# A half that opens with two pieces' sums, and count banks copied in pairs, in an embedding-bag kernel

### What is the reference?

```python
# idx (512, 16, 20), emb (16, 12500, 64), W0 (1024, 512), W1 (512, 256), W2 (256, 1)
pooled = jax.vmap(lambda w, i: w[i].mean(axis=1), in_axes=(0, 1), out_axes=1)(emb, idx)
cat = pooled.reshape(B, -1)
h = jax.nn.relu(cat @ W0 + b0)
h = jax.nn.relu(h @ W1 + b1)
out = (h @ W2 + b2)[:, 0]
```

### What does the change do?

Four things are done at once. (1) A half opens with the hi and mid sums of pieces 0 and 1 and their lo sums, and the first burst of counts comes after these; before, it came after the hi and mid sums of piece 0 alone. The second burst follows pieces 2 and 3. With it, the splitting of pieces moves: piece 3 from the end of a second half to the start of the first half after it, and piece 2 ahead of the one-hots. (2) The two banks of a step are copied by one instruction of 980 elements instead of two of 490: six steps on ScalarE, three (1, 4, 7) on VectorE. The number of elements is the same; before, ScalarE took 12 of the 18 bank copies of a half and VectorE 6. (3) The slot sums are placed after other halves, now only after first halves, at times two together. (4) GpSimd adds the table offset to the gather indices itself; before, VectorE did.

```diff
-    ACT_STEPS = (1, 4, 7)
-    DVE_STEPS = STEPS - len(ACT_STEPS)
+    KEEPS = ((0, 2, 3, 5, 6, 8), (1, 4, 7))
...
     def slot_sums_in(u):
-        return [g for g in range(NG) if min(-(-(3 * g + 1) // 2), NH) == u]
+        return [g for g in range(NG) if min(2 * max(0, -(-(33 * g - 5) // 50)), NH) == u]
...
+        ps_pair = [ctx.enter_context(nc.psum_tensor(f"ps_count{k}", [P, 1024], F32)) for k in range(BANKS)]
+        ps_count = [[pair[:, 512 * g:512 * g + 512] for g in range(2)] for pair in ps_pair]
+        def pair_kept(hb, s):
+            n = min(BS, Y - s * BS)
+            return (counts[hb][:, :, 2 * s * BS:2 * (s * BS + n)].rearrange("p h (y g) -> p h y g", g=2),
+                    ps_pair[s % BANKS][:].rearrange("p (g c) -> p g c", g=2)[:, :, 0:n * CH]
+                    .rearrange("p g (y h) -> p h y g", h=CH))
...
+            pool.wait_ge(gather_idx_landed, 16)
+            for t in list(range(TD, T)) + ([TG0] if XB > 0 else []):
+                nc.gpsimd.tensor_scalar(idx_rows[:, t - TG0, :, :], idx_in[:, :, (t - TG0) * J:(t - TG0 + 1) * J],
+                                        float(t * V), None, ALU.add).then_inc(gather_idx_made, 1)
...
 (VectorE)
-                if s in ACT_STEPS:
+                if s not in KEEPS[1]:
                     return
-                nc.vector.tensor_copy(counts[hb][:, :, 2 * s * BS + 1:2 * (s * BS + n):2],
-                                      count_bank(s)[1][:, 0:n * CH].rearrange("p (y h) -> p h y", h=CH)
-                                      ).then_inc(kept[1], 1)
+                dst, src = pair_kept(hb, s)
+                nc.vector.tensor_copy(dst, src).then_inc(kept[1], 1)
...
+                if hb == 0:
+                    split(t, 3)
                 keep_burst(0)
...
                 keep_burst(2)
+                if hb == 1 and counting:
+                    split(t + 1, 2)
...
                 if comparing:
                     one_hots((u + 2) // 2, (u + 2) % 2)
-                if hb == 1 and counting:
-                    split(t + 1, 2)
-                    split(t + 1, 3)
                 for g in slot_sums_in(u):
                     sum_slot(g)
...
 (ScalarE: the same order of splits, and)
-                for g in range(2 if s in ACT_STEPS else 1):
-                    last = nc.scalar.activation(counts[hb][:, :, 2 * s * BS + g:2 * (s * BS + n) - 1 + g:2],
-                                                count_bank(s)[g][:, 0:n * CH].rearrange("p (y h) -> p h y", h=CH),
-                                                ACT.Copy)
-                last.then_inc(kept[0], 1)
+                dst, src = pair_kept(hb, s)
+                nc.scalar.activation(dst, src, ACT.Copy).then_inc(kept[0], 1)
...
 (TensorE, a half)
-                sum_hi_mid(0)
+                for k in (0, 1):
+                    sum_hi_mid(k)
+                for k in (0, 1):
+                    sum_lo(k)
                 count_burst(0)
-                sum_lo(0)
-                for k in (1, 2, 3):
+                for k in (2, 3):
                     sum_hi_mid(k)
                 count_burst(1)
-                for k in (1, 2, 3):
+                for k in (2, 3):
                     sum_lo(k)
```

More of the change, by code:

```diff
@@ L64, in embedding_bags_mlp @@
     BANKS = 3
-    ACT_STEPS = (1, 4, 7)
-    DVE_STEPS = STEPS - len(ACT_STEPS)
+    KEEPS = ((0, 2, 3, 5, 6, 8), (1, 4, 7))
     PIECE_CUTS = (slice(0, PC * D // 2), slice(PC * D // 2, PC * D))
     H_PIECES, Q_PIECES = (0, 8, 15, 22), (0, 6, 11, 17, 22)
-    EARLY = 4
     assert 2 * D == P and BT == 4 and C == 2 and (T - TD) % 2 == 0 and NH in (2 * TD - 1, 2 * TD) and TD % 2 == 0 and NP * PC == CH and PC % 2 == 0
@@ L177, in embedding_bags_mlp @@
         ps_sum = [psum(f"ps_sum{hb}") for hb in range(2)]
-        ps_count = [[psum(f"ps_count{k}_{g}") for g in range(2)] for k in range(BANKS)]
+        ps_pair = [ctx.enter_context(nc.psum_tensor(f"ps_count{k}", [P, 1024], F32)) for k in range(BANKS)]
+        ps_count = [[pair[:, 512 * g:512 * g + 512] for g in range(2)] for pair in ps_pair]
         ps_turned = ps_count[2]
@@ L326, in _ @@
         def _(dve):
[L328 to L331, removed]
             def spread_indices(i):
@@ L354, in _ @@
             spread_indices(0)
-            dve.wait_ge(gather_idx_landed, 16)
-            gather_indices(TD)
             dve.wait_ge(numbers_made, 2)
@@ L434, in keep @@
             def keep(t, hb, s):
-                if s in ACT_STEPS:
+                if s not in KEEPS[1]:
                     return
-                n = min(BS, Y - s * BS)
                 dve.wait_ge(counted, (2 * t + hb) * STEPS + s + 1)
-                nc.vector.tensor_copy(counts[hb][:, :, 2 * s * BS + 1:2 * (s * BS + n):2],
-                                      count_bank(s)[1][:, 0:n * CH].rearrange("p (y h) -> p h y", h=CH)
-                                      ).then_inc(kept[1], 1)
+                dst, src = pair_kept(hb, s)
+                nc.vector.tensor_copy(dst, src).then_inc(kept[1], 1)
             def keep_sum(t, hb, upper):
@@ L464, in _ @@
             first_one_hots()
[L465 to L468, removed]
             for s in range(BANKS):
@@ L473, in _ @@
                 keep(0, 0, s)
+            split(0, 1)
             one_hots(0, 1)
-            for k in range(1, EARLY):
-                split(0, k)
+            split(0, 2)
             def sum_slot(g):
@@ L589, in keep @@
             def keep(t, hb, s):
-                n = min(BS, Y - s * BS)
+                if s not in KEEPS[0]:
+                    return
                 act.wait_ge(counted, (2 * t + hb) * STEPS + s + 1)
-                for g in range(2 if s in ACT_STEPS else 1):
-                    last = nc.scalar.activation(counts[hb][:, :, 2 * s * BS + g:2 * (s * BS + n) - 1 + g:2],
-                                                count_bank(s)[g][:, 0:n * CH].rearrange("p (y h) -> p h y", h=CH),
-                                                ACT.Copy)
-                last.then_inc(kept[0], 1)
+                dst, src = pair_kept(hb, s)
+                nc.scalar.activation(dst, src, ACT.Copy).then_inc(kept[0], 1)
             def keep_sum(t, hb):
@@ L658, in second_half @@
                     weigh(t + 1, 1)
-                if first_next:
-                    split(t + 1, 2)
-                    split(t + 1, 3)
                 keep_sum(t, 1)
@@ L719, in count @@
                 if s >= BANKS:
-                    pe.wait_ge(kept[0], (2 * t + hb) * STEPS + s - BANKS + 1)
-                    pe.wait_ge(kept[1], (2 * t + hb) * DVE_STEPS + s - BANKS + 1 - sum(x <= s - BANKS for x in ACT_STEPS))
+                    for k, steps in zip(kept, KEEPS):
+                        before = sum(x <= s - BANKS for x in steps)
+                        if before or hb or not isinstance(t, int) or t > 0:
+                            pe.wait_ge(k, (2 * t + hb) * len(steps) + before)
                 for yy in range(n):
@@ L731, in half @@
             def half(t, hb, following, part=None):
-                for k, steps in zip(kept, (STEPS, DVE_STEPS)):
-                    pe.wait_ge(k, (2 * t + hb + 1) * steps)
+                for k, steps in zip(kept, KEEPS):
+                    pe.wait_ge(k, (2 * t + hb + 1) * len(steps))
                     pe.sem_inc(pe_gate, 1)
```

### What did one profiled run look like?

The page is one execution under the profiler, slowest core; times in us unless marked ns, Lnnn a source line. Parts: engine busy times, 40 slices in busy tenths (PEclk is TensorE's granted clock), DMA queues, the critical chain, the costliest instruction groups (busy, mean ns, idle before and its releaser), DMA issues.

```text
span 567.0 us, 16354 instructions
## 1 busy us (share of the span) xinstructions
PE 526.9 (93%) x6614; PEld 402.7 (71%) x6614; DVE 463.1 (82%) x703; ACT 407.3 (72%) x510; POOL 389.1 (69%) x371
## 2 busy tenths in 40 slices
PE   1599997998998999999999899899999899899998
PEld 1377775876876777777877678677878678677543
DVE  6997899699799699799799689889889689875500
ACT  5897787698778788688787787788787688672002
POOL 1777777777777777777777777777777715777000
PEclk9999998999999999899999899999999899999999
DMA  7245233333334333244333233334233213457000
GB/s 201 57 122 155 58 93 121 93 89 121 93 89 123 89 91 121 58 114 127 70 108 120 56 93 114 90 89 148 63 95 117 85 49 79 144 130 171 6 0 0
DMA packets 28458, 54.45 MB, mean 96 GB/s; under 512 B 9603, under 2 KB 10883, under 8 KB 28420
## 3 DMA queue, kind: packets, MB, share of 16 engines
q1 hardware_dynamic: 16900, 42.11, 24.1%
q0 software_dynamic: 11520, 11.82, 10.5%
HBM read 53.90 MB, written 0.00 MB: 95 GB/s over the span
## 4 chain that ended last, share of the span: by engine, by line
PE 42%; DVE 40%; ACT 9%; issue 8%; DMA 1%; DVEq 0%; SPq 0%; ACTq 0%
PE ps_sum L759 19%; PE ps_sum L769 11%; DVE rest L396 10%; DVE onehot_h L408 9%; DVE counts L440 8%; ACT onehot_h L576 7%; DVE lo L402 7%; DVE onehot_q L408 6%; PE ps_count L725 5%; PE ps_count L834 5%; PE ps_sum L862 1%; ACT counts L594 1%; DMA idx_y<-in_r_idx 1%; ACT onehot_h L615 1%; PE ps_count L820 0%
## 5 line engine op out<-in xcount | busy, mean ns | idle before, releaser
L320 POOL DMA_INDIRECT rows<-in_L_rec_emb,idx_rows x360 | 387.5, 1076 | 135.3 <-issue 108.8
L759 PE MATMUL ps_sum<-counts,hi_mid 128*128 128x258 fp8e3 x2254 | 286.3, 282 | 2.1 <-ACT counts L594 2.1
L759 PEld LDWEIGHTS ps_sum<-counts,hi_mid 128*128 128x128 bf16 x2254 | 212.3, 98 | 69.0 <-issue 22.4
L594 ACT ACTIVATE counts<-ps_count 128x490 int32<-128x490 f32 (+1 forms) x276 | 157.8, 686 | 43.7 <-PE ps_count L725 39.8
L769 PE MATMUL ps_sum<-counts,lo 128*64 128x258 fp8e3 x2254 | 153.9, 285 | 0.0
L769 PEld LDWEIGHTS ps_sum<-counts,lo 128*64 128x64 bf16 x2254 | 121.1, 110 | 17.2 <-issue 5.9
L440 DVE CAST counts<-ps_count 128x490 int32<-128x490 f32 x138 | 82.7, 644 | 48.1 <-PE ps_count L725 44.9
L576 ACT ACTIVATE onehot_h<-onehot_h,worth 128x4312 bf16<-128x4312 bf16 x22 | 85.6, 3889 | 36.2 <-DVE onehot_h L408 36.2
L402 DVE TENSOR_TENSOR lo<-rest 128x448 bf16<-128x448 f32 x168 | 99.3, 632 | 2.9
L586 ACT ACTIVATE hi_mid<-rest 128x896 bf16<-128x896 bf16 x84 | 80.6, 959 | 24.4 <-DVE rest L396 23.6
L396 DVE TENSOR_TENSOR rest<-values 128x448 f32<-128x448 f32 x168 | 97.0, 618 | 0.7
(11 more groups left out here) (43 smaller groups left out, 59.8 us busy)
## 6 DMA issues: line engine op xcount, KB each, us to landing
values<-in_L_rec_emb SPq DMA_DIRECT2D x84, 448.0 KB, 4.0
rows<-in_L_rec_emb,idx_rows POOLq DMA_INDIRECT x360
counts<-in_L_rec_W SPq DMA_DIRECT2D x2, 768.0 KB, 10.0
idx_y<-in_r_idx SPq DMA_DIRECT2D x2, 300.0 KB, 4.9
w<-in_L_rec_W SPq DMA_DIRECT2D x1, 512.0 KB
counts<-in_L_rec_W SPq DMA_DIRECT2D x1, 512.0 KB, 12.6
idx_in<-in_r_idx SPq DMA_DIRECT2D x1, 200.0 KB, 3.0
idx_y<-in_r_idx SPq DMA_DIRECT2D x2, 60.0 KB, 2.8
```

The costliest lines, as they stand in the source:

```text
L320: nc.gpsimd.indirect_dma_start(rows[:, g % SLOTS, j, :], None, emb_rows, bass.IndirectOffsetOnAxis(ap=idx_rows[:, t - TG0, n, j:j + 1].bit ...
L594: last = nc.scalar.activation(counts[hb][:, :, 2 * s * BS + g:2 * (s * BS + n) - 1 + g:2], count_bank(s)[g][:, 0:n * CH].rearrange("p (y h ...
L759: nc.tensor.matmul(ps_sum[hb][:, 0:BH], hi_mid[:, k, c, :, :].rearrange("p a d -> p (a d)"), count_bytes[hb][:, k * PC + c, 0:F, :], start ...
```

### How long did it take before?

| What | Number |
|---|---|
| Median of 3 runs | 571.07 us |
| The profiled execution: own time, span | 568.82 us, 567.0 us |
| PE busy | 526.9 us (93%) |
| DVE busy | 463.1 us (82%) |
| ACT busy | 407.3 us (72%) |
| POOL busy | 389.1 us (69%) |
| Chain that ended last | PE 42%, DVE 40%, ACT 9%, issue 8% |
| Gathers (POOL) | 360, 1076 ns each, 0.30 us from one to the next; 13.10 to 525.1 us |
| One-hots of a half (DVE) | 2.4 us for `onehot_h`, 3.2 us for `onehot_q` |
| Weighing of a half (ACT) | 3.89 us |
| Splitting a piece (DVE) | 1.16 us for `rest`, 1.16 us for `lo` |
| Sum of a slot (DVE) | 2.43 us |
| Last sums of halves end, last gathered bag used | 525.8 us, 543.9 us |

### Faster or slower?

Change in run time: -4.8%.

The changed kernel took 543.09 us, the median of 4 runs (542.67 to 543.99), against 571.03 us for the kernel before beside it: a ratio of 0.9515, 95% interval 0.9488 to 0.9542, or 27.9 us less. The prediction was 549 us with a range of 543 to 557; the time lies just inside its lower end.

The account below looks back on a forecast made before the run. The prediction took TensorE, nearly full but paced by a ring through VectorE and ScalarE, to bound the loop. Its terms, 571 - 19.4 - 3 - 1 + 2, gave about 549 us, range 543 to 557 us.

Parts of the forecast that it names:

- What bounds the loop: In the loop, TensorE is nearly full but paced by a ring through VectorE and ScalarE: counts, one-hots, weighing, counts again.
- The price of the stalls: In 18 halves from 107.53 to 498.85 us, stalls cost 18 x 1.08 = 19.4 us, nearly all of which should go.
- the ring: The loop's cycle through VectorE and ScalarE, said to pace TensorE: counts, one-hots, weighing, counts again.
- The 2 us given back: VectorE stays tight, 39 us of work in 41.3 us of two halves, unevenly spread; may give back 2 us.
- The early halves: The halves before 107 us stall too, and were given 3 us of gain.
- The sum: Whole kernel: 571 - 19.4 - 3 - 1 + 2 = about 549 us.
- The change of kind: On TensorE, one change of matmul kind fewer in a half may bring 1 us more.
- The paired copies: Count copies: some 1.1 us for 980 elements against two of 0.6 to 0.7; little off ScalarE, nothing on VectorE.
- the feared 590 us: Rival: alternating PSUM banks in one copy runs at half rate, 2.5 us a pair, about 590 us; chance of slower 0.04.
- The gathers: Gather stream of 360 x 1.38 us starts earlier, loses a 15.2 us slot-sum wait, ends near 505 us; no new end.

### Why was the prediction right, and where it was off?

The kernel takes 23 halves of tables through TensorE one after another. In the kernel before, TensorE waited again and again for `onehot_h`, which VectorE compares and ScalarE weighs, before it could count for the next half. The main cause of the gain is that two pieces' sums ahead of the first burst of counts cover this wait: with only TensorE's order changed the kernel took 546.13 us against 571.44, and its waits for the weighed one-hots fell from 20.5 us to 0.5.

**What bounds the loop: right. The price of the stalls: right as a sum, but not made of what was thought.** The prediction took 20.66 us as a half without stalls and 21.74 as the mean, and expected the difference over 18 halves, 19.4 us, to go nearly whole. These halves lost 18.3 us in all; from the third of them on they take 20.61 us each, and the first two (43.2 us together) take 2 us more than that. The prediction took the loss for waits, as TensorE's waits for the weighed one-hots came to 20.5 us. Only 14.5 us of these lay in the 18 halves, in 8 places of at most 2.2 us; the other 6.0 us, with the longest wait of 3.3 us, lay ahead of them. The rest of the loss in the 18 halves was mostly the lowered clock behind three of the waits, 4.4 us. That 19.4 and 20.5 came out so close was chance.

**Why VectorE was late: missed.** That moving the slot sums could itself end the stalls was no part of the forecast. It is a second remedy, and in the steady loop a sufficient one. With the slot sums alone moved to first halves the kernel took 550.34 us, and sixteen halves in a row took 20.67 us each. The trace of before has the pattern in its marks, two halves from each line to the next:

```profile
239.76 1.77 PE ps_sum L759 x14
...
281.02 1.77 PE ps_sum L759 x14
...
325.69 1.77 PE ps_sum L759 x14
```

The first two halves took 41.3 us; no slot sum stood at the end of the second half in them. The next two took 44.7 us (1.45 us of this is the lowered clock); there one did. A slot sum of 2.4 us in a second half, behind the splits of pieces 2 and 3, makes VectorE late for the next copies of counts, then for the one-hots, and then TensorE waits. Taken out there, the ring keeps up; covered on TensorE, its lateness does no harm. Hence the gains do not add: 20.7 us and 25.3 us alone, but 27.9 us for the whole change. With the old places put back into the changed kernel it took 546.65 us.

**The 2 us given back: too much.** Some 2 us were set aside for first halves that would have four pieces' splits and the slot sums on VectorE. TensorE's idle time over the 18 halves is 1.2 us, and all of it lies in the first two, where VectorE also prepares indices: 0.4 us for the `mid` of piece 3, and 0.8 us for a copy of counts that VectorE came to only behind two slot sums (4.8 us). In the other sixteen TensorE was never idle, with VectorE busy for 309.57 of 329.82 us (94%). The Trainium skill, "Perfetto Trace Analysis", section "Identifying the Most-Contended Engine", takes VectorE's occupancy as a fair measure of how close it is to its roofline. By that VectorE was the most likely next end, and at 94% the trace shows that a queue with room in the right places can be this full and still not delay TensorE.

**The early halves: mis-sized.** They and the start were put at 3 us, without a reason for the size; they gave 2.7 us before the second half's mark and 5.2 us in the next two halves, 7.8 us together. The reason was in the trace: 6.0 of the 20.5 us of waits for the weighed one-hots lay there, and behind the longest the lowered clock cost some 1.2 us more.

**The sum.** Its terms add up to 549.6 us, given as 549, and 543.09 were measured. The early halves gave 4.8 us more than they were put at. For the 18 halves the terms come to 18.4 us (19.4 and 1, less the 2 given back, if these are put there), and 18.3 were measured; that parts which were off make up so close a whole is luck. A further 1.7 us lie between the medians, which differ by 27.9 us, and the two profiled executions, whose spans differ by 26.2.

**The change of kind: too much.** One change between kinds of matmuls fewer in a half was put at 1 us. The 20.66 us is the longer half of two: from 239.76 to 281.02 us two halves without a stall took 41.26 us, 20.63 each. Against 20.61 in the changed kernel that is 0.3 to 0.4 us in 18 halves, and no run tells what brought it.

**The paired copies: right, with a limit that was shown.** A copy of 980 elements was put at 1.1 us. It took 1.17 us on VectorE, against two of 0.67 for 490 elements, and 1.00 us on ScalarE, against two of 0.70. Alternating between two banks cost nothing that the durations show, so the feared 590 us, from 2.5 us for a pair, did not come. (That case was priced too low: six pairs at 2.5 us in two halves, in place of twelve copies of 0.64, bring VectorE's 38.5 us of before to about 46, not 43.5.) With the paired copies alone the kernel took 571.06 us against 571.05: ScalarE had less to do and waited longer for VectorE's one-hots, 53.0 us against 36.2. The Trainium skill, "Perfetto Trace Analysis", section "Optimizing Scalar/DVE Operations", says that each instruction pays an access overhead and that grouping helps if the engine is saturated. The trace agrees with the first part on ScalarE, 35.6 us less of busy time for 97% of the elements; on VectorE it was 2.0 us less for 107%. The run agrees with the condition: ScalarE, busy for 72% of the span before, was not saturated.

**The gathers: right.** They were expected to end near 505 us and not to set the end. They start at 7.3 us instead of 13.1, as GpSimd makes its own indices once they land, lost the 15.2 us wait for a slot sum, and end at 507.6 us. The last slot is summed at 509.1 us, after VectorE has waited 8.5 us for its rows, but TensorE has other work until 517.9 us; the end of the kernel from the last mark is 68.1 us in both kernels.

**What stays open.** GpSimd's making of the indices was not tried alone. The changed kernel with the slot sums put back (546.65 us) has it and the paired copies over the kernel with the new order of sums and splits alone (545.17 us), and is 1.5 us slower, so together the two bring no gain that these runs show in that setting. Of the 27.9 us, 25.3 come with TensorE's order alone; the last 2.6 us are not divided further. Why the clock fell behind three of the eight waits in the 18 halves and not behind the others stays open, too.

### What carries over to other kernels?

Where an engine that is nearly full waits again and again for the end of a ring through others, look for work of its own that can go ahead of the wait: here 3.5 us of sums against waits of at most 3.3. Then look at which rounds stall, not at the sum of the waits: the rounds with a stall had one small job in a queue that had no room there, and moving it alone gave 20.7 us, against 27.9 for the whole change. Take the waits of the same stretch as the loss that they are to explain: the waits of the whole span nearly matched the loss of the loop, and both the early halves and the clock were missed by it. Two remedies for one wait do not add, so price the second by what the first leaves.

### What did the runs show of the hardware?

Some waits cost more than their length. After a wait of 1.92 us TensorE's granted clock was 0.52 over the next 3.1 us, and after one of 3.34 us it was 0.50 over 3 us, the level of 1.2 GHz. It was not so each time: after waits of 1.78 and 2.06 us, at 141 and 185 us, the clock stayed at 1.00, and so it did after the longest of the loop, 2.15 us at 488.5 us. The timeline of the kernel before in a half without a wait, and then behind the wait of 1.92 us (start us, duration us):

```profile
292.15 1.01 PE L769 MATMUL ps_sum<-counts,lo 128*64 128x258 fp8e3 x14
293.10 5.15 PE L759 MATMUL ps_sum<-counts,hi_mid 128*128 128x258 fp8e3 x42
...
313.95 1.37 PE L725 MATMUL ps_count<-onehot_h,onehot_q 60*128 60x98 bf16 x30 [1.92 <-ACT onehot_h L576]
315.25 1.72 PE L769 MATMUL ps_sum<-counts,lo 128*64 128x258 fp8e3 x14
316.89 5.39 PE L759 MATMUL ps_sum<-counts,hi_mid 128*128 128x258 fp8e3 x42
322.21 0.87 PE L725 MATMUL ps_count<-onehot_h,onehot_q 60*128 60x98 bf16 x30
```

30 count matmuls took 1.37 us there and 0.87 us in the next burst, 14 lo matmuls 1.72 us against 1.01 at the full clock, and 42 hi and mid matmuls 5.39 us against 5.15. That is 1.45 us on top of 1.92. Behind the waits that ended at 228.0 and 443.6 us it was 1.46 and 1.45 us, so 4.4 of the 4.95 us by which the busy time of the 18 halves fell are the clock, a gain that the prediction had not counted apart. The Trainium skill, "TensorE: Matmul & The Clock Gate", section "What's actually happening", has the clock at one of two levels, 1.2 or 2.4 GHz, by how busy the array has been; the windows agree, with 0.50 behind a wait and 1.00 in every window of the changed kernel from 24 to 500 us.
